# When and where the expert weights are split into two half-width parts in the prologue

## The diff under test

The two loads of the stage are issued right behind the first input and the vectors, ahead of all other weights, each with a semaphore of its own. VectorE makes `weh` and `wel` of both halves right after the first statistics of sequence 0, in iteration -4. GpSimd's scaling and subtraction and its constant `wscale` are gone.

```diff
@@ sync
             sp.dma_start(vec[:], vecs).then_inc(vecs_in.sem, 16)
+            for h in range(H):
+                sp.dma_start(wstage[:, h], w_expert[h * P:(h + 1) * P, :]).then_inc(stage_in[h].sem, 16)
             sp.dma_start(wa[:], w_attn.rearrange("m (h p) c -> p m h c", p=P)).then_inc(attn_w_in.sem, 16)
...
-            def stage_experts():
-                for h in range(H):
-                    sp.dma_start(wstage[:, h], w_expert[h * P:(h + 1) * P, :]).then_inc(stage_in.sem, 16)
...
-            schedule(sp, body, {-4: stage_experts, -3: gather_biases})
+            schedule(sp, body, {-3: gather_biases})
@@ gpsimd
-            nc.gpsimd.memset(wscale[:], WSCALE).then_inc(pool_const.sem, 1)
...
-            def expert_low_parts():
-
-                for h in range(H):
-
-                    pool.wait_ge(weh_ready.sem, h + 1)
-                    nc.gpsimd.tensor_tensor(wstage[:, h], wstage[:, h], wscale[:].to_broadcast([P, NE * C]),
-                                            ALU.mult).then_inc(wel_ready.sem, 1)
-                    pool.wait_ge(wel_ready.sem, 2 * h + 1)
-                    nc.gpsimd.tensor_tensor(wel[:, h, :], wstage[:, h], weh[:, h, :],
-                                            ALU.subtract).then_inc(wel_ready.sem, 1)
-
-            schedule(pool, body, {-2: expert_low_parts})
+            schedule(pool, body)
@@ vector
-            def expert_high_part(h):
-                dve.wait_ge(stage_in.sem, stage_in.per * H)
-                v.tensor_scalar(weh[:, h, :], wstage[:, h], WSCALE, None, ALU.mult).then_inc(weh_ready.sem, 1)
+            def expert_parts():
+
+                for h in range(H):
+                    dve.wait_ge(stage_in[h].sem, stage_in[h].per)
+                    v.tensor_scalar(weh[:, h, :], wstage[:, h], WSCALE, None, ALU.mult).then_inc(weh_ready.sem, 1)
+                    dve.wait_ge(weh_ready.sem, h + 1)
+                    v.scalar_tensor_tensor(out=wel[:, h, :], in0=wstage[:, h], scalar=WSCALE, in1=weh[:, h, :],
+                                           op0=ALU.mult, op1=ALU.subtract).then_inc(wel_ready.sem, 1)
...
                     stats_front()
+                    if is_first(n):
+                        expert_parts()
                     if on(a):
                         running_maximum()
                         differences()
...
-            schedule(dve, body, {-4: constants, -3: lambda: expert_high_part(0), -2: lambda: expert_high_part(1)})
+            schedule(dve, body, {-4: constants})
```

More of the change, by code:

```diff
@@ L100, in build @@
         minus_half = sb("minus_half", [P, NT])
-        wscale = sb("wscale", [P, 1])
         sqrt_c = sb("sqrt_c", [P, NT])
@@ L187, in build @@
         bias_in = sig("bias_in", 16 * 2)
-        stage_in = sig("stage_in", 16)
+        stage_in = [sig(f"stage_in_{h}", 16) for h in range(H)]
         decay_exp = sig("decay_exp", 1)
-        pool_const = sig("pool_const", 14)
+        pool_const = sig("pool_const", 13)
         early_const = sig("early_const", 1)
@@ L193, in build @@
         weh_ready = sig("weh_ready", H)
-        wel_ready = sig("wel_ready", 2 * H)
+        wel_ready = sig("wel_ready", H)
         brow_in = sig("brow_in", 16 * 5)
```

## What the kernel has to compute

```python
x = x + attn(layernorm(x))            # k, v, r projections, wkv scan over 512 steps, Wo
def ffn(x):
    x1 = x + silu(pw(conv(x)))
    logits = x1 @ router_w.T + router_b
    rw = softmax of the top two logits, spread over 8 experts
    ye = silu(einsum('bsd,eod->bseo', x1, expert_w) + expert_b)
    h = rmsnorm(x1 + einsum('bse,bseo->bso', rw, ye) @ out_w.T + out_b)
    return h + up(gelu(down(h)))
x = x + ffn(layernorm(x))
```

## Baseline

| what | value |
|---|---|
| median of 3 runs | 982.94 us |
| the profiled execution's own time | 982.2 us |
| its span in the trace | 980.4 us |
| busy in the span: PE, DVE, ACT, POOL | 90%, 88%, 73%, 23% |
| first expert product on PE starts at | 111.29 us |
| PE busy from 60 to 70 us and from 70 to 80 us | 1.97 us, 2.27 us |
| PE busy from 160 to 200 us | 39.69 us of 40 |
| GpSimd scaling of one half of the stage | 3.60 us at 68.55, 4.45 us at 84.76 |
| GpSimd subtraction for one half | 4.94 us at 72.22, 4.85 us at 89.29 |
| expert load: issue, to landing | 12.58 us, 6.8 us (median of the two, 1 MB each) |
| first GpSimd chain of the first norm | 6.89 to 9.94 us, nine small operations of 0.20 us and one of 1.02 us |

### Its profile

One profiled execution on the slowest core, in us unless ns is written; L12 is line 12 of the kernel. 1 busy time (PEld: TensorE's weight loads), 2 busy tenths in 40 slices (PEclk: granted clock), 3 DMA queues, 4 the chain that ended last, 5 costly groups with the idle time before them and its releaser, 6 DMA issues. The chain is left out here.

```text
span 980.4 us, 15792 instructions
## 1 busy us (share of the span) xinstructions
PE 886.0 (90%) x4288; PEld 483.6 (49%) x4288; DVE 863.2 (88%) x1577; ACT 720.5 (73%) x1233; POOL 227.5 (23%) x477
## 2 busy tenths in 40 slices
PE   3554999999999999999999999999999999969895
PEld 2232455554555555554555555555555555535543
DVE  4999799999999999999999999999999998957562
ACT  4755688786978788787878788687878788545643
POOL 3485222113130222113130222113131221111000
PEclk9776999999999999999999999999999999979998
DMA  6110010101010010101010010101001000100000
GB/s 210 44 43 1 1 44 1 65 1 66 0 43 21 0 64 0 64 0 64 0 42 22 0 64 0 64 0 64 0 22 42 22 22 1 44 1 22 1 22 21
DMA packets 28772, 29.66 MB, mean 30 GB/s; under 512 B 2090, under 2 KB 28484, under 8 KB 28484
## 3 DMA queue, kind: packets, MB, share of 16 engines
q1 hardware_dynamic: 28740, 29.27, 8.8%
HBM read 20.87 MB, written 8.39 MB: 30 GB/s over the span
## 5 line engine op out<-in xcount | busy, mean ns | idle before, releaser
L1295 DVE SCALAR_TENSOR_TENSOR comb<-ye,rw,comb 128x256 f32<-128x256 f32 x448 | 216.3, 483 | 24.9 <-ACT ye L729 10.5
L729 ACT ACTIVATE ye<-pe 128x512 f32<-128x512 f32 x256 | 151.6, 597 | 105.2 <-PE pe L469 90.9
L469 PE MATMUL pe<-weh,x1l 128*128 128x512 f16 x512 | 194.0, 379 | 0.0
L468 PE MATMUL pe<-wel,x1h 128*128 128x512 f16 x512 | 194.0, 379 | 0.0
L467 PE MATMUL pe<-weh,x1h 128*128 128x512 f16 x512 | 194.0, 379 | 0.0
L409 POOL TENSOR_TENSOR msv<-ms,rms_eps_c 128x2 f32<-128x2 f32 x32 | 14.9, 466 | 398.0 <-ACT sq L749 398.0
L465 PE MATMUL pe<-brow,ones 128*128 128x512 f16 x256 | 97.3, 380 | 9.0 <-ACT ye L729 9.0
L380 POOL TENSOR_TENSOR mo<-st 128x4 f32<-128x4 f32 x32 | 12.1, 377 | 317.4 <-DVE st L1101 179.6
L468 PEld LDWEIGHTS pe<-wel,x1h 128*128 128x128 f16 x512 | 50.0, 98 | 60.5
L469 PEld LDWEIGHTS pe<-weh,x1l 128*128 128x128 f16 x512 | 50.1, 98 | 60.4
L467 PEld LDWEIGHTS pe<-weh,x1h 128*128 128x128 f16 x512 | 50.1, 98 | 50.3
(11 more groups left out here) (154 smaller groups left out, 1986.1 us busy)
## 6 DMA issues: line engine op xcount, KB each, us to landing
xa<-in_x SPq DMA_DIRECT2D x16, 512.0 KB, 3.6
xres<-in_x SPq DMA_DIRECT2D x16, 512.0 KB, 4.4
out_y<-yo SPq DMA_DIRECT2D x16, 512.0 KB, 2.9
ye<-in_w_expert SPq DMA_DIRECT2D x2, 1024.0 KB, 6.8
wa<-in_w_attn SPq DMA_DIRECT2D x1, 1024.0 KB, 7.8
wpw<-in_w_pw SPq DMA_DIRECT2D x1, 256.0 KB, 6.0
wout<-in_w_out SPq DMA_DIRECT2D x1, 256.0 KB, 6.2
wdown<-in_w_down SPq DMA_DIRECT2D x2, 64.0 KB, 4.7
```

The source lines that it names most:

```text
L468: nc.tensor.matmul(dst, x1h[:, h, tok], wel[:, h, cols], start=False, stop=False)
L469: mm = nc.tensor.matmul(dst, x1l[:, h, tok], weh[:, h, cols], start=False, stop=h == H - 1)
L729: act.activation(ye[:, i % NY, :], pe[:, i % 2, :], ACT.Silu, scale=1.0 / WSCALE).then_inc(ye_ready.sem, 1)
L1295: v.scalar_tensor_tensor(out=comb[:, t, :], in0=src, scalar=rw[:, t, e:e + 1], in1=comb[:, t, :], op0=ALU.mult, op1=ALU.add).then_inc(comb ...
```

## Forecast, written ahead of the run

TensorE bounds the steady state, but waits mostly for VectorE in the fill before the first expert product. 10.6 us saved minus 3 us lost early gives about 7.5 us: 975.4 us, range 971.5 to 979.5.

## Timing with the edit

Run time went down by 0.98%.

The changed kernel takes 972.4 us (median of 4 runs, 970.01 to 976.06) against 983.15 us of the kernel before (4 runs, 982.54 to 983.56). The ratio is 0.9902, 95% interval 0.9883 to 0.9921: about 1% faster. The four times of the changed kernel lie 6 us apart, those of the kernel before 1 us. The profiled execution of the changed kernel is the slowest of its four, 976.06 us, with a span of 974.3 us; so the traces compare a difference of 6.1 us (980.4 to 974.3), and the medians one of 10.75 us.

A forecast was written before the change was run, and what follows sets the result against it.

The forecast's parts named there:

- what is saved there reaches the end one for one: Fill, before the first expert product at 111.29 us: TensorE waits mostly for VectorE, so savings there reach the end fully.
- 14.5 us taken from VectorE: Late fill on VectorE: about 10.8 us of three stretched instructions, 2.5 us of one scan, 1.21 us of the late high part.
- about 10.6 us count at the xr projection: xr projection on TensorE, which waits 8.38 us for VectorE: should start about 10.6 us earlier, the rest being hidden.
- those that it named: New waits in the fill: the mixing of sequence 2 for ScalarE's fading, about 74 us, and the scans for kk's copies.
- the mixing of sequence 2: Fill on VectorE: it would then wait for ScalarE's fading, at about 74 us, hiding some of the saving.
- the early split costs about 3 us: GpSimd's first norm chain, up to 9.94 us: held by the split's long instructions, ends about 3 us later; the shift passes on.
- a small operation of 1.18 us: GpSimd's small operations: said to take 1.18 us instead of 0.20 us when VectorE is busy.
- The split's own 7.0 us: VectorE before its first mixing: 7.2 us of new work would just fit 8.74 us idle, if halves land at about 8 and 10 us.
- the attention weights land about 5 us later: Early loads: the attention weights land about 5 us later, still before they are needed.
- The strongest way to the other side: Early fill: longer loads, split and attention weights finish near 20 us; early loss of 10 us or more, giving about 984 us.
- the early term: Start of the fill: about 3 us lost because the split's long VectorE instructions hold GpSimd's first norm chain.

The follow-up runs named there:

- nearly the same program: Changed kernel with GpSimd's four large operations put back, the subtraction into a spare tile nobody reads: 983.86 us, ratio to before 1.0025.

## Afterwards

### Why the prediction was right, and where its size was off

**The main cause.** The kernel got faster because GpSimd's four large operations on the expert weights (3.6 to 4.9 us each) no longer run beside VectorE in the last stretch of the fill, where the start of the first expert product hangs on VectorE. In the kernel before they stretched four instructions of VectorE in the attention of sequence 1: the sum with vv (`num<-num,vv`) to 4.66 us, the product with tr (`num<-tr,num`) to 4.98 us, a scan to 3.72 us and the difference fd to 4.89 us. Each is 1.2 us long in the changed kernel. Two runs show that this is the cause and not a companion of it. With these operations put back into the changed kernel, writing to a tile that nobody reads, the time went from 971.4 to 983.9 us, above the 982.0 us that the kernel before took on the same chip. With only these operations taken out of the kernel before, and the low parts made by VectorE at the old late places, it took 974.7 us, 7.2 us less than before.

**Step by step.** The prediction said that TensorE waits mostly for VectorE in the fill (the time up to the first expert product) and that what is saved there reaches the end one for one. Right: the first expert product came 6.6 us earlier in the trace and the span ended 6.1 us earlier; in six traces of five kernels the stretch from that product to the end was 868.3 to 869.6 us.

It said that of 14.5 us taken from VectorE about 10.6 us count at the xr projection on TensorE, because ScalarE's work then becomes the limit. Right in mechanism and size: the projection started 6.23 us earlier (91.50 against 97.73 us) although the sum with vv had started 4.20 us later, which makes 10.4 us, and the new idle times of VectorE are waits for ScalarE (1.98 us for tr, 1.38 us for the first convolution tap, 1.02 us for kk). The wait for tr, the longest, was not among those that it named; the mixing of sequence 2, which it expected to wait, waited 0.28 us.

It had no term for TensorE's clock. In all six traces the first expert product starts 7.8 to 7.9 us after the xr projection ends, and the eight matmuls of that projection took from 3.70 to 6.50 us: 5.77 us in the kernel before, 5.40 and 3.70 us in two traces of the changed one. It took 3.70 us where the granted clock was 1.00 (2.4 GHz), after waits of 2.22 and 2.40 us, and 6.50 us where the clock was 0.75 from 90 to 100 us, after a wait of 4.75 us; after a wait of 2.40 us it also took 5.40 us once. So in these traces up to 2.1 us of what is saved come from there.

It said that the early split costs about 3 us, because VectorE's instructions hold up the chain of small GpSimd operations of the first norm, on which the first mixing (`xk` of sequence 0 on VectorE) waits by way of ScalarE. The mechanism is right and the term was too small for the traced execution: the chain ended 5.91 us later (15.85 against 9.94 us), and with it the first mixing. The prediction gave no working for the 3 us and went by a small operation of 1.18 us; in the trace each of the last three took the length of one VectorE instruction (2.27, 1.18 and 2.25 us) and the pow, the longest of the chain, 1.88 us in place of 1.02. The kernel before has one small operation of 2.17 us as well, from 23.01 us, beside VectorE's scans. At the sum with vv 4.2 us of it were left. With the split held back until the chain was through, the first mixing came at 16.86 us in place of 21.38 us, so that 4.5 of the 5.91 us are GpSimd's wait. The split's own 7.0 us on VectorE fit into idle time in the changed kernel, as predicted; with the split held back they cost the other 1.4 us. That kernel's 970.0 us against 971.4 us of the unaltered one is within the spread of both.

It said that the attention weights land about 5 us later and still in time. Right: 14.3 us (issued at 2.71, landed 11.6 us later) in place of 9.6 us, and needed at 22.9 us. The strongest way to the other side, an early loss of 10 us or more because the split and those weights end near 20 us, did not happen: the split ended at 15.8 us.

**The total.** 975.4 us was predicted, 972.4 us measured, inside the range; a saving of 7.5 us against one of 10.75 us by the medians, while the one profiled execution saved 6.1 us. The measured median is 0.9 us above the lower end of the range (971.5 us), with two of the four times below that end, so that it lies inside is in part luck: the early term was too small, and the clock was left out. The early cost also differs between executions. A trace of nearly the same program, in which VectorE began the split 0.43 us later because the first half of the expert weights came later, had the chain end at 12.83 us in place of 15.85 us and the first mixing 3.0 us earlier. That the fastest executions of the changed kernel, at 968 to 970 us, are ones with the short chain fits this, but no trace of such an execution is at hand, and it can't be all: with the split held back until the chain was through the four times still lay 4 us apart. There the mean granted clock of TensorE went with the time: 0.971 in the execution of 972.5 us, 0.976 and 0.977 in the three of 968.4 to 970.6 us. In the changed kernel it was 0.975 to 0.977 in the four executions of 968.4 to 970.5 us and 0.971 to 0.973 in three of the four of 972.5 to 976.1 us; the fourth, 973.9 us at 0.977, is a traced one with the long chain. So the clock and the chain both seem to have a part, which no run separates. How the 6 us divide stays open.

**How the two engines hold each other.** In the kernel before, GpSimd's first scaling ran from 68.55 to 72.15 us on GpSimd, and the sum with vv, started at 68.57 us, ended at 73.23 us: the end of the other plus 1.08 us, about its own length of 1.23 us. The product with tr, the scan and the difference fd also ended 1.07 to 1.08 us after the GpSimd operation beside them. They look not slowed in proportion, but as if they had stood still. The Trainium skill, page "SBUF — State Buffer", section "SBUF: two separate sides", says that GpSimd and certain VectorE instructions (two SBUF inputs, or a two-port mode) share a pair of ports that is held for a whole instruction by whoever starts first, and that the other is fully blocked. With that rule the trace agrees in both directions: the 3.6 to 4.9 us of GpSimd block VectorE late in the fill, and VectorE's 2.29 us low part blocks a GpSimd operation of 0.20 us until it takes 2.27 us. One row goes against "whoever starts first": in the changed kernel the pow began at 8.16 us, 0.61 us before VectorE's first high part, and still ended with it, at 10.04 against 10.00 us.

### What to carry to other kernels

When VectorE is on the critical path and GpSimd runs long elementwise work beside it, look for single VectorE instructions several times their usual length: work handed to an idle GpSimd can cost VectorE more than doing it there, here 13.3 us of stretching (3.4, 3.7, 3.7 and 2.5 us) to save two instructions of 2.29 us. The same holds the other way: before putting long instructions into VectorE's idle time, see whether a chain of small GpSimd operations runs on the path then, and count one whole VectorE instruction for each operation that is left (here 1.2 or 2.3 us in place of 0.20 us). Compare the spread of the times too, since an order that hangs on when a load lands makes one profiled execution a poor measure of the median.

### What the runs showed that was not expected

Three of GpSimd's 128x4 operations, 0.20 us each when alone, took 5.7 us together beside three VectorE instructions, and 0.43 us in the start of those instructions went with 3.0 us in the end of the chain. The time of one projection on TensorE, 3.70 to 6.50 us by the granted clock, moved the first expert product by up to 2.8 us. The times of the changed kernel spread over 6 us, those of the kernel before over 1 to 2 us.
